# TensorE's transposed adds ahead of the B row and the piecework of each scan step, in a Mamba and mixture-of-experts layer

**Profile.** How to read it: one execution, slowest core, us unless ns; L and a number is a source line. 1 busy time by engine, 2 the same in 40 slices (tenths; PEclk the granted TensorE clock), 3 DMA queues, 4 the chain that set the end, 5 groups by cost and what they waited for, 6 DMA issues and landing times. The chain is left out here.

```text
span 4241.0 us, 51953 instructions
## 1 busy us (share of the span) xinstructions
PE 3444.8 (81%) x16640; PEld 2235.1 (53%) x16864; DVE 3820.7 (90%) x3339; ACT 2690.8 (63%) x4674; POOL 3238.1 (76%) x1477
## 2 busy tenths in 40 slices
PE   7878788878787888787878888867687667999998
PEld 3455455555555555555555555555455545555554
DVE  1899999999999999999999999999999985676776
ACT  4777778777877787778777777777677651111110
POOL 0899999999999999999999999999999980000000
PEclk9899999999999999999999998989898888999999
DMA  4566666666666666666666666655566654112110
GB/s 143 188 217 210 215 219 230 217 227 207 218 208 216 219 227 216 227 206 217 206 217 216 227 216 222 206 206 199 204 208 210 201 181 153 60 65 83 59 65 15
DMA packets 342819, 789.81 MB, mean 186 GB/s; under 512 B 32008, under 2 KB 157456, under 8 KB 338480
## 3 DMA queue, kind: packets, MB, share of 16 engines
q1 hardware_dynamic: 342576, 786.80, 55.4%
HBM read 709.10 MB, written 77.59 MB: 185 GB/s over the span
## 5 line engine op out<-in xcount | busy, mean ns | idle before, releaser
L1132 POOL TENSOR_TENSOR c_sb<-state,c_sb 128x1024 f32<-128x1024 f32 x1024 | 2445.6, 2409 | 189.5 <-DVE state L1049 186.9
L597 PEld LDWEIGHTS y_ps<-ident,c_sb 128*128 128x128 f32 x8192 | 1030.4, 152 | 469.7 <-issue 296.3
L857 ACT ACTIVATE decay<-delta,neg_a 128x1024 f32<-128x1024 f32 x896 | 1019.6, 1140 | 368.9 <-DVE state L1049 366.0
L597 PE MATMUL y_ps<-ident,c_sb 128*128 128x128 f32 x8192 | 1164.3, 291 | 55.0 <-POOL c_sb L1132 54.3
L1049 DVE TENSOR_TENSOR_SCAN state<-decay,carry,u_ps 128x1024 f32<-128x1024 f32 x448 | 1044.7, 2343 | 12.3
L1049 DVE TENSOR_TENSOR_SCAN state<-decay,u_ps 128x1024 f32<-128x1024 f32 x448 | 1018.1, 2283 | 12.2
L1027 DVE TENSOR_TENSOR u_ps<-dx,u_ps 128x1024 f32<-128x1024 f32 x688 | 831.9, 1209 | 27.5 <-PE u_ps L559 27.5
L559 PE MATMUL u_ps<-parts,row_sel 128*128 128x512 bf16 x1153 | 414.5, 429 | 368.1 <-DVE state L1049 318.8
L1324 POOL TENSOR_SCALAR rs<-mv 128x4 f32<-128x4 f32 x32 | 7.3, 228 | 694.8 <-DVE mv L1497 694.8
L847 ACT ACTIVATE dxs<-dxT,bT 128x128 f32<-128x128 f32 x1664 | 506.2, 388 | 0.0
L1395 PE MATMUL pE<-w_exp,x1T 128*128 128x512 f32 x1024 | 460.4, 598 | 27.8 <-DVE v L1581 27.8
(11 more groups left out here) (133 smaller groups left out, 3984.1 us busy)
## 6 DMA issues: line engine op xcount, KB each, us to landing
c_sb<-bc_rows SPq DMA_DIRECT2D x1024, 512.0 KB, 6.1
decay<-bc_rows SPq DMA_DIRECT2D x128, 512.0 KB, 3.9
win<-xi_all SPq DMA_DIRECT2D x24, 1030.0 KB, 8.1
xi_all<-io SPq DMA_DIRECT2D x64, 256.0 KB, 2.9
y_half<-ys SPq DMA_DIRECT2D x64, 256.0 KB, 7.5
y_fwd<-y_half SPq DMA_DIRECT2D x64, 256.0 KB, 6.1
y_all<-ys SPq DMA_DIRECT2D x64, 256.0 KB, 7.5
y<-y_all SPq DMA_DIRECT2D x16, 1024.0 KB, 5.4
```

Of the source, the lines that this page charges most:

```text
L597: last = nc.tensor.matmul(y_ps[:, k * P:(k + 1) * P], c_sb[:, r % CRING, k * P:(k + 1) * P], ident[:, :], is_transpose=True, start=(n == 0 ...
L857: nc.scalar.activation(decay[:, s % DECAYS, :], delta[:, g % 2, :], ACT.Exp, scale=neg_a[:, unit_of(u)[2], m, n:n + 1]).then_inc(decay_rea ...
L1132: nc.gpsimd.tensor_tensor(out=c_sb[:, s % CRING, :], in0=state[:, s % RING, :], in1=c_sb[:, s % CRING, :], op=ALU.mult).then_inc(hc_ready, 1)
```

**Timings so far.**

| | before |
|---|---|
| median of the timed runs | 4244.46 us |
| profiled execution, its own time | 4242.81 us |
| its span | 4241.0 us |
| scan stage | about 34 of the 40 slices; DVE is in the highest tenth (9) in 32 of them |
| busy over the whole span | DVE 90%, PE 81%, POOL 76%, ACT 63% |
| reduce (L597), idle of PE before it | 55.0 us, of it 54.3 us until POOL's product |
| scan (L1049), idle of DVE before it | 24.5 us |

**Reference program.**

```python
def step(h, inp):
    xt, dlt, bt, ct = inp
    h = jnp.exp(dlt[:, :, None] * A) * h + (dlt * xt)[:, :, None] * bt[:, None, :]
    return (h, jnp.einsum('bdn,bn->bd', h, ct))
_, ys = lax.scan(step, h0, xs)
y = ys.transpose(1, 0, 2) + Dp * xc
```

**Patch.** In each step TensorE now issues the `reduce` of three (or four) steps back first, then the B row or the drive of this step, then the pieces. Nothing is added or left out, and no wait is changed.

```diff
                 def unit(u, j, s):
+                    m, o = divmod(j, NS)
+                    if s >= LAG + 1 and LAG < o <= CATCH_UP_AT[m]:
+                        reduce(s - LAG - 1)
+                    if s >= LAG and (o < LAG or o >= CATCH_UP_AT[m]):
+                        reduce(s - LAG)
                     if act_driven(s):
                         turn_drive(s)
                     elif not pool_driven(s):
                         spread(u, j, s)
                     pieces(u, j)
-                    m, o = divmod(j, NS)
-                    if s >= LAG + 1 and LAG < o <= CATCH_UP_AT[m]:
-                        reduce(s - LAG - 1)
-                    if s >= LAG and (o < LAG or o >= CATCH_UP_AT[m]):
-                        reduce(s - LAG)
```

**Predicted.** VectorE was taken to set the pace in the scan stage, GpSimd close behind. Boundary losses less 0.7 us won back gave 3.6 us a unit, 57 us in 16 units; forecast 4298 us, range 4258 to 4345 us.

**Outcome.** The edit cost 0.57% of the run time.

The kernel after takes 4270.66 us (median of 4 runs, 4269.05 to 4273.26) against 4246.19 us (4242.57 to 4250.64) of the kernel before on the same chip: ratio 1.0057, 95% interval 1.0042 to 1.0072. That is 24.5 us slower, where 54 us were forecast. The profiled execution took 4269.94 us, its span is 4268.2 us; before, 4242.81 and 4241.0 us.

What follows compares the result with a forecast made beforehand.

Steps and rivals of the forecast that it cites:

- VectorE sets the pace, GpSimd is close behind, and the B row now follows a product one step younger: Scan stage: VectorE waited only 27.5 us for B rows, GpSimd idled 189.5 us; B row follows product s - 3, not s - 4.
- The size of the cost, 57 us: Scan stage: VectorE held back where GpSimd is queued up, 3.6 us a unit, 57 us over 16 units.
- 37 us at the boundaries of two units: Start of a unit: B row would come at 2020.3, where VectorE began its product at 2018.01; 2.3 us lost each.
- 32 us at the last two boundaries within a unit: The two group boundaries after the end of group 0: GpSimd should be later there, an estimated 1 us lost at each.
- 11 us won back: Per unit, some 0.7 us of the loss returns where VectorE waited for something else.
- The time taken for add and B row, 1.63 us: TensorE after GpSimd's product ends: 1.04 us for the add and 0.59 us for the B row.
- Once VectorE has been held back, GpSimd idles more later, so the loss isn't recovered.: Scan stage after a delay: GpSimd's later idling keeps the whole loss, 57 us over 16 units.

**Why the prediction missed the size.**

The forecast was 4298 us, slower by 54 us; measured were 4270.66 us, slower by 24.5 us. The direction was right and the cost came near; a gain was missing.

- **VectorE sets the pace, GpSimd is close behind, and the B row now follows a product one step younger.** Right, with one omission. VectorE's idle time before its drive product rose from 27.5 to 99.1 us, TensorE's before the add from 55.0 to 453.7 us, 430.3 us of it until GpSimd's product. With each add moved one step later again the kernel took 4243.02 us against 4242.59 us of the kernel before, but TensorE's order was then that of before save for one add in each group. When the add was moved ahead of the pieces but left behind the B row, the kernel took 4233.26 us. The omission: an add now also stands between the B rows of steps 3 and 4 of a group, where none stood.
- **The size of the cost, 57 us.** It came out near the 71.6 us measured, and in part by luck. A unit has 64 steps in four groups of 16. The sum had 37 us at the boundaries of two units, 32 us at the last two boundaries within a unit, nothing elsewhere and 11 us won back. Measured were 29.0 us more at steps 62 and 0 of a unit, 10.7 us at the last two boundaries, 2.1 us at the first, 41.9 us in the fifth to ninth steps of the groups, for which the sum had no term, and 12.5 us that went away at step 51. In 25.4 us of the 41.9 (steps 5, 21 and 37) TensorE had not waited for GpSimd at all, but was behind with its own work. The time taken for add and B row, 1.63 us, was that at full clock: of the 107 waits in the scan (84.9 us without the first, 14.2 us, at its start) 74 with 59.7 us stood before a B row that took about 1.06 in place of 0.59 us. At step 62 the waits were 1.8 to 2.1 us in the seven units with such a row and 0.15 to 0.91 us in the eight others.
- **"Once VectorE has been held back, GpSimd idles more later, so the loss isn't recovered."** This is the step that failed. GpSimd's idle time before its products rose by 13.2 us only, from 189.5 to 202.7 us, and most of the loss was recovered. VectorE's softplus correction, made once in 16 steps from two SBUF tiles, doesn't run beside GpSimd's products. Before, in 14 of 16 units, it ran into two of them queued at step 8 and took 3.8 to 4.5 us in place of 1.2. With VectorE held back a few steps earlier, GpSimd has no queue there: the 64 corrections fell from 129.5 to 82.7 us, 46.8 us less. With this collision taken out of both orders the sentence holds: GpSimd's idle time rose from 181.7 to 261.4 us, and the new order cost 78.6 us.

The main cause of the measured outcome is thus two effects of the same delay: 71.6 us more waiting of VectorE for the B row, and 46.8 us less waiting of the correction for GpSimd, inside its own duration. The rest of the account, for the two profiled executions: VectorE's scans waited 5.4 us less (32.2 us before, 26.8 after; 7.7 us went away before the scans of GpSimd's drives). VectorE's busy time fell by 37.5 us and not by 46.8, since the drives took 2.1 us more and neighbouring records overlapped 7.0 us less. 71.6 - 5.4 - 37.5 = 28.7 us, where the two spans lie 27.2 us apart and the medians 24.5 us.

The runs show both effects apart. With the correction's first input read from PSUM and its logarithm left out, the kernel before took 4190.74 us, 51.9 us less than unchanged, and the kernel after 4269.35 us, about the same as unchanged. What no run separates is how much of the 71.6 us is the wait for the younger product and how much is TensorE's own queue at the lower clock.

The Trainium skill states the rule for this, in "SBUF — State Buffer", section "Who interferes with whom": "A DVE instruction with two SBUF inputs contends with a GpSimd instruction that reads SBUF". By that rule, the trace agrees: `logs` and `series` both lie in SBUF and the correction took up to 4.47 us; with one input in PSUM all 63 took 1.198 to 1.201 us. A row that showed it, the correction of 3.84 us at 2048.45, stood in the trace before the change. Its length should have been set beside the 1.20 us of the shortest one.

**What to carry to other kernels.**

In an in-order queue, an instruction that waits for a slower partner makes everything behind it wait. Before moving one ahead, compute for each kind of step when its input is ready and when the next consumer needs what is behind it, and take the engine's own durations at the clock that the trace shows at that place. Leave a step of slack: here one step cost 24.5 us, and 78.6 us without the collision.

When an instruction can't run beside another engine's, as this correction beside GpSimd's products, it pays inside its own duration, not as idle time. Compare the least and the greatest duration of each line; a line at 1199/1350/4466 ns (least, middle, greatest) is a wait in disguise. This correction became free of it by taking one input from PSUM: that gave 51.9 us here, twice what the change cost (the arithmetic of that run was cut, so a full version was not tried).

A delay that is added at one place can shorten a wait at another. So count the loss against all waits of the pacing engine, those hidden in durations too.

**What the runs showed of the hardware.**

A correction that meets a running product of GpSimd ends 1.08 us after a product's end, but not always the same one's. In the example at 2048.45 it started during the first of two products, which ended at about 2048.88 (2046.55 + 4.66/2), and had to let the second pass as well, until 2051.21. In 15 of the 63 corrections of the kernel before it went like this. In 16 GpSimd was idle, and in 32 the correction went in behind the running product, as here at step 40 of the same unit (VectorE, then GpSimd):

```profile
2156.22 1.31 DVE L1018 SCALAR_TENSOR_TENSOR series<-logs,series 128x1024 f32<-128x1024 f32 x1
```

```profile
2154.08 8.15 POOL L1132 TENSOR_TENSOR c_sb<-state,c_sb 128x1024 f32<-128x1024 f32 x3
```

There the next product paid: the three took 8.15 us, where three undisturbed ones take 7.00 us. All 31 corrections at steps 40 and 57 were of this kind, and 14 of 16 at step 8 of the other. What decides between the two was not found. Where VectorE was first, GpSimd's two products took 5.74 us, 1.08 us more than the 4.66 us of an undisturbed pair. Over the run its products averaged 2409 ns before and 2421 ns after; with the correction reading PSUM they averaged 2368 and 2365 ns in the two orders.

At the unit's end TensorE's clock fell after a wait. The kernel after, in four stretches around step 62 (the third number from the end is the granted clock):

```profile
2010.00:2026.00 16.00, 14.28 (x72) 8.88 (x72) 15.90 (x9) 14.19 (x29) 14.68 (x7) 1.00 0.85 279
2026.00:2031.00 5.00, 2.56 (x17) 1.72 (x16) 4.96 (x4) 4.57 (x12) 5.00 (x3) 1.00 0.41 150
2031.00:2034.00 3.00, 2.86 (x11) 2.44 (x12) 0.87 (x2) 3.00 (x10) 3.00 (x3) 0.54 0.00 0
2034.00:2040.00 6.00, 6.00 (x39) 4.56 (x39) 5.62 (x3) 1.18 (x3) 6.00 (x3) 0.94 0.24 61
```

After the stretch in which TensorE was busy for 2.56 of 5 us, the clock stood near its lower level (0.54, where 0.5 is 1.2 GHz) just when the late add and B row had to be made: the add took 1.92 in place of 1.04 us, the B row 1.06 in place of 0.59 us. The kernel before had such stretches too (0.50 from 2028 to 2033 us), and over the scan stage (180 to 3500 us) both kernels had a mean clock of 0.91. There the B rows had slack enough to take it.
